# Attention decoder block on eight cores: input and output in halves, bias rows as spread loads, new instruction orders

### Which function is being tuned?

```python
x1 = layernorm(x, g1, b1);  q, k, v = split(x1 @ sa_wqkv)
res = x + merge(softmax(mask_causal_pad(q @ k.T * scale)) @ v) @ sa_wproj + sa_bproj
xq, xs = layernorm(res, g2, b2), layernorm(y, g2, b2)
k2, v2 = split(xs @ ed_wkv);  q2 = xq @ ed_wq
res2 = res + merge(softmax(q2 @ k2.T * scale) @ v2) @ ed_wproj + ed_bproj
h = relu(layernorm(x, g3, b3) @ ff_w1 + ff_b1)
x2 = res2 + h @ ff_w2 + ff_b2
# second layer, one head of 256
q1, k1, v1 = x2 @ Wq.T + bq, y @ Wk.T + bk, y @ Wv.T + bv
out = softmax(where(mask == 0, -1e9, q1 @ k1.T)) @ v1 + x2
```

### What does the change do?

x is loaded as rows 0 to 55 on SyncE's queue and rows 56 to 111 on ScalarE's; the channel vectors (`cols`) go from first on ScalarE's queue to second on SyncE's. The bias rows are loaded with one row read for all 112 partitions, and `rows_s` and its evictions are gone. Two fillers lose one matmul of two each. The last product, its add and its store are done in two halves of 128 columns; the second half is stored by SyncE and the first by ScalarE. The load order, the orders of all engines and the bank table are new.

```diff
-WARM = (4, 3, 2, 2, 2, 2, 2)
+WARM = (4, 3, 2, 1, 1, 2, 2)
 PE_ORDER = """
-    warm.0 warm.1 cT warm.2 warm.3 x_T.1 x_T.0 pad_s warm.4 k.0 q.0 q.1 k.1 sa_s.0 sa_s.1 sa_s.2 sa_s.3
-    rows_s.0 rows_s.1 k1.1.0 k1.1.1 k1.0.0 k1.0.1 sa_t.1 sa_t.0 v sa_t.3 sa_t.2 up.6 sa_rT.0 up.1 sa_v.0
-    sa_v.2 sa_v.3 sa_v.1 sa_rT.1 up.4 proj.0 proj.1 y_T.0 y_T.1 up.2 up.7 up.3 up.0 k2.0.0 r_T.0 r_T.1 k2.0.1
-    q2.0 v2.1 x_s.0 up.5 k2.1.0 v2.0 q2.1 dn.0 x_s.1 v2.2 k2.1.1 dn.1 dn.2 x_s.2 x_t.1.0 x_t.0.2 v1.0 x_rT.0
-    x_t.0.0 x_t.0.3 x_t.1.3 dn.3 x_s.3 x_t.0.1 x_t.1.1 x_t.2.2 x_t.2.3 x_t.1.2 x_v.0 x_t.2.1 x_t.3.1 x_t.2.0
-    x_t.3.0 x_t.3.3 res_T x_rT.1 x_t.3.2 x_v.1 x_v.2 x_v.3 proj2.0 proj2.1 s1_o warm.5 q1.0 q1.1 s1.0 s1.1
-    v1.1 v1.2 pT.0 r2 pT.1 out.0 out.1 warm.6""".split()
+    warm.0 warm.1 cT warm.2 warm.3 x_T.0 x_T.1 pad_s warm.4 k.0 q.0 q.1 k.1 sa_s.0 sa_s.1 sa_s.2 sa_s.3
+    k1.1.0 k1.1.1 k1.0.0 k1.0.1 sa_t.1 v1.0 sa_t.0 v sa_t.2 sa_t.3 sa_rT.0 sa_v.0 sa_v.1 sa_v.2 sa_v.3
+    sa_rT.1 proj.0 up.5 proj.1 up.6 y_T.0 y_T.1 up.0 up.1 up.3 k2.0.0 r_T.0 r_T.1 k2.0.1 q2.0 q2.1 up.7 x_s.0
+    k2.1.0 v2.0 k2.1.1 up.4 up.2 x_t.0.2 x_t.0.0 x_s.2 x_t.0.3 dn.0 x_t.0.1 v2.1 dn.1 x_s.1 x_t.2.2 v2.2 dn.2
+    x_t.1.3 x_t.2.1 dn.3 x_s.3 x_v.0 x_t.2.0 x_t.1.1 x_t.1.0 x_t.1.2 x_t.3.3 x_t.2.3 x_t.3.0 x_t.3.1 x_t.3.2
+    res_T x_rT.1 x_rT.0 x_v.1 x_v.2 x_v.3 proj2.0 proj2.1 warm.5 s1_o q1.0 q1.1 s1.0 s1.1 v1.1 v1.2 pT.0 pT.1
+    r2 out.1.0 out.0.0 out.1.1 out.0.1 warm.6""".split()
...
 DVE_ORDER = """
...
-    x_te.1.1 x_rx.1 x_te.2.0 x_te.2.1 x_te.2.2 x_rTe.1 x_ae.0 x_ae.1 x2T s1_f q1_e.1 s1_mx v1_e.1 pT_e.0
-    v1_e.2 l1_r r2b fin""".split()
...
+    x_rb.1 x_te.3.1 x_rTe.0 x_te.3.2 x_ae.0 x_ae.1 x2T s1_f q1_e.1 s1_mx pT_e.0 r2b v1_e.2 l1_r fin.1 fin.0""".split()
...
 LOADS = """
-    x wqk.0 wqk.1 wkT yT y wv w1 wproj wkv2 mask wq2 wproj2 w2 wvT wqT""".split()
+    x wqk.0 wqk.1 yT wkT y wvT wv wproj w1 ba wkv2 wproj2 wq2 mask wqT bv w2""".split()
...
                 if s == "x":
-                    load("x", x_in[:, :], x)
+                    load("x", x_in[0:T // 2, :], x[0:T // 2, :])
+                    load("cols", col_rows[:, :], cols)
...
+                if s in ("ba", "bv"):
+                    n = ("ba", "bv").index(s)
+                    load(s, brow[:, n, :], rows_d[n:n + 1, :].to_broadcast([T, C]))
...
-            sp.wait_ge(result_set, 1)
-            sp.dma_start(out, result[:, :]).then_inc(stored, 16)
-            sp.wait_ge(stored, 16)
+            sp.wait_ge(result_set[1], 1)
+            sp.dma_start(out[:, P:C], result[:, P:C]).then_inc(stored, 16)
+            sp.wait_ge(stored, 32)
...
-            act.dma_start(col_rows[:, :], cols).then_inc(loaded["cols"], 16)
+            act.dma_start(x_in[T // 2:T, :], x[T // 2:T, :]).then_inc(loaded["x"], 16)
             act.dma_start(padu[:, :], pad).then_inc(loaded["pad"], 16)
-            act.dma_start(row_in[:, :], rows_d).then_inc(loaded["rows"], 16)
...
+            act.wait_ge(result_set[0], 1)
+            act.dma_start(out[:, 0:P], result[:, 0:P]).then_inc(stored, 16)
...
-                    dve.scalar_tensor_tensor(out=result[:, :], in0=t[0:T, 0:C], scalar=l1rs[:, :], in1=r2b[:, :],
-                                             op0=ALU.mult, op1=ALU.add).then_inc(result_set, 1)
+                    dve.scalar_tensor_tensor(out=result[:, P * n:P * n + P], in0=t[0:T, 0:P], scalar=l1rs[:, :],
+                                             in1=r2b[:, P * n:P * n + P], op0=ALU.mult, op1=ALU.add)\
+                       .then_inc(result_set[n], 1)
...
-                if kind == "rows_s":
-                    once.wait_ge(ones_set, 2)
-                    once.wait_ge(loaded["rows"], 16)
-                    t = opened(s)
-                    mm(t[0:T, 0:C], ones_f[:, :], row_in[:, C * n:C * n + C], start=True, stop=True)\
-                        .then_inc(filled[where[s]], 1)
...
-                        last = mm(t[0:T, 0:C], p1T[:, j, :], v1[:, j, :], start=(j == 0), stop=(j == NJ - 1))
+                        last = mm(t[0:T, 0:P], p1T[:, j, :], v1[:, j, P * n:P * n + P], start=(j == 0), stop=(j == NJ - 1))
```

More of the change, by code:

```diff
@@ L46 @@
-    x_t.3.0 x_t.3.3 res_T x_rT.1 x_t.3.2 x_v.1 x_v.2 x_v.3 proj2.0 proj2.1 s1_o warm.5 q1.0 q1.1 s1.0 s1.1
-    v1.1 v1.2 pT.0 r2 pT.1 out.0 out.1 warm.6""".split()
-ACT_ORDER = """
[L50 to L54, removed]
@@ L56 @@
-DVE_ORDER = """
[L57 to L61, removed]
-    x_te.1.1 x_rx.1 x_te.2.0 x_te.2.1 x_te.2.2 x_rTe.1 x_ae.0 x_ae.1 x2T s1_f q1_e.1 s1_mx v1_e.1 pT_e.0
-    v1_e.2 l1_r r2b fin""".split()
+    warm.0 warm.1 cT warm.2 warm.3 x_T.0 x_T.1 pad_s warm.4 k.0 q.0 q.1 k.1 sa_s.0 sa_s.1 sa_s.2 sa_s.3
@@ new lines @@
+    r2 out.1.0 out.0.0 out.1.1 out.0.1 warm.6""".split()
+ACT_ORDER = """
+    chan x1T.0 x3T.0 sa_m.3 sa_m.1 q_e.0 sa_x.1 sa_x.0 sa_x.2 sa_x.3 k1_e.0 sa_rb.0 v_e sa_te.3 sa_rTe.0 y_hat.2
+    k1_e.1 y_hat.0 v1_e.0 xsT.0 up_e.6 xsT.1 up_e.5 up_e.3 up_e.0 xqT.0 q2_e.1 x_x.0.1 x_x.0.2 x_x.0.3
+    x_x.0.0 v2_e.0 x_te.0.2 up_e.2 x_te.0.0 x_x.2.2 x_x.2.0 x_x.2.3 x_x.2.1 up_e.7 x_te.0.1 x_te.0.3 x_x.1.3
+    v2_e.2 x_x.1.2 x_x.1.1 x_x.1.0 x_rb.0 x_te.1.3 x_x.3.3 x_x.3.1 x_x.3.0 x_x.3.2 x_te.1.2 x_te.1.0 x_te.3.3
+    x_rTe.1 x_te.3.0 pre2 q1_e.0 s1_x.0 s1_x.1 v1_e.1 pT_e.1""".split()
@@ new lines @@
+DVE_ORDER = """
+    x_st x_ag x_ep x_hat pad_b x1T.1 hide sa_m.0 x3T.1 sa_m.2 k_e.0 q_e.1 k_e.1 sa_mx.1 sa_mx.2 sa_mx.0
+    sa_mx.3 sa_u.3 y_st sa_rx.0 y_ag sa_te.1 sa_te.0 sa_sm.3 y_ep sa_te.2 sa_rx.1 sa_rb.1 sa_ae.0 y_b
+    sa_rTe.1 sa_ae.1 y_hat.1 res r_st r_ag r_ep r_hat xqT.1 k2_e.0 q2_e.0 x_mx.0.1 x_mx.0.2 x_mx.0.3 x_mx.0.0
+    up_e.1 k2_e.1 up_e.4 x_mx.2.2 x_mx.2.0 x_mx.2.3 x_mx.2.1 v2_e.1 x_mx.1.3 x_mx.1.1 x_mx.1.2 x_mx.1.0
+    x_te.2.1 x_te.2.2 x_rx.0 res2 x_mx.3.3 x_mx.3.1 x_mx.3.0 x_te.2.0 x_mx.3.2 x_te.1.1 x_te.2.3 x_rx.1
+    x_rb.1 x_te.3.1 x_rTe.0 x_te.3.2 x_ae.0 x_ae.1 x2T s1_f q1_e.1 s1_mx pT_e.0 r2b v1_e.2 l1_r fin.1 fin.0""".split()
@@ L65 @@
 POOL_ORDER = """
-    x_rs y_rs xb sa_rb.1 r_rs x_rb.0""".split()
+    x_rs y_rs xb r_rs""".split()
 LOADS = """
-    x wqk.0 wqk.1 wkT yT y wv w1 wproj wkv2 mask wq2 wproj2 w2 wvT wqT""".split()
+    x wqk.0 wqk.1 yT wkT y wvT wv wproj w1 ba wkv2 wproj2 wq2 mask wqT bv w2""".split()
 BANKS = [t.split() for t in (
[8 rows of a table removed]
[8 rows of a table added]
 )]
@@ L136, in build_program @@
     cols = given("cols", [NVEC, P])
-    rows_d = given("rows", [1, 2 * C])
+    rows_d = given("rows", [2, C])
     weights = {n: given(n, [P, w]) for n, w in (
@@ L161, in build_program @@
         ffb1 = chan_all[:, 10 * CC:NVEC]
-        row_in = sb("row_in", [1, 2 * C])
         brow = sb("brow", [T, 2, C])
@@ L181, in build_program @@
         ones_b = sb("ones_b", [1, T], BF16)
-        ones_f = sb("ones_f", [1, T])
         half = sb("half", [P, 1])
@@ L252, in build_program @@
         loaded = {n: sem(f"{n}_loaded") for n in (
-            "x", "y", "yT", "wqk.0", "wqk.1", "cols", "pad", "mask", "rows", *weights)}
+            "x", "y", "yT", "wqk.0", "wqk.1", "cols", "pad", "mask", "ba", "bv", *weights)}
         warm_set, ident_zeroed, ident_set, half_set = (sem(n) for n in ("warm_set", "ident_zeroed", "ident_set", "half_set"))
@@ L274, in build_program @@
         s1_max_set, l1p_set, l1sum_set, l1rs_set = (sem(n) for n in ("s1_max_set", "l1p_set", "l1sum_set", "l1rs_set"))
-        result_set, stored = sem("result_set"), sem("stored")
+        result_set, stored = [sem(f"result_set_{c}") for c in range(CC)], sem("stored")
         x_max_nth = {}
@@ L325, in _ @@
             pool.memset(ones_b[:, :], 1.0).then_inc(ones_set, 1)
-            pool.memset(ones_f[:, :], 1.0).then_inc(ones_set, 1)
             pool.memset(vaug[:, :, :].rearrange("p (g e) w -> p g (e w)", e=2)[:, :, D:2 * W - D], 0.0)\
@@ L351, in _ @@
                     pool.tensor_tensor(bsum[:, :], chan[:, BED, :], chan[:, BF2, :], ALU.add).then_inc(bsum_set, 1)
-                    once.wait_ge(loaded["x"], 16)
-                    once.wait_ge(emptied[where["rows_s.0"]], cleared["rows_s.0"])
+                    once.wait_ge(loaded["x"], 32)
+                    once.wait_ge(loaded["ba"], 16)
                     pool.tensor_tensor(xb[:, :], x_in[:, :], brow[:, 0, :], ALU.add).then_inc(xb_set, 1)
@@ L373, in _ @@
                 n = int(args[0]) if args else 0
-                if kind == "rows_e":
-                    t = f"rows_s.{n}"
-                    act.copy(brow[:, n, :], take(t)[0:T, 0:C]).then_inc(emptied[where[t]], 1)
                 if kind in ("sa_rb", "x_rb"):
@@ L535, in _ @@
                 n = int(args[0]) if args else 0
-                if kind == "rows_e":
-                    t = f"rows_s.{n}"
-                    dve.tensor_copy(brow[:, n, :], take(t)[0:T, 0:C]).then_inc(emptied[where[t]], 1)
                 if kind in ("sa_rb", "x_rb"):
@@ L727, in _ @@
                     t = take("r2")
```

(26 more changed lines are left out.)

### Where does the old version spend its time?

The page is one execution under the profiler, slowest core; times in us unless marked ns, Lnnn a source line. Parts: engine busy times, 40 slices in busy tenths (PEclk is TensorE's granted clock), DMA queues, the critical chain, the costliest instruction groups (busy, mean ns, idle before and its releaser), DMA issues.

```text
span 57.3 us, 1225 instructions; the slowest of 8 cores (56.8 to 57.3 us)
## 1 busy us (share of the span) xinstructions
PE 53.4 (93%) x446; PEld 38.3 (67%) x447; DVE 34.6 (60%) x100; ACT 30.6 (53%) x103; POOL 4.9 (9%) x19
## 2 busy tenths in 40 slices
PE   1999999999999999999999999999999999998930
PEld 0324499666898797656957747866988987587700
DVE  3554495799996482206847927979949215245530
ACT  0640392399999169842953943972989601134000
POOL 5512000000290003000000020000000000000000
PEclk9999999999999999999999999999999999999999
DMA  0598999999999996000000000000000000000002
GB/s 0 170 127 184 299 297 244 363 350 323 285 279 376 384 279 254 21 6 0 0 11 0 0 0 0 0 0 0 0 0 0 11 0 0 0 0 0 0 1 79
DMA packets 2461, 6.23 MB, mean 109 GB/s; under 512 B 302, under 2 KB 666, under 8 KB 2200
## 3 DMA queue, kind: packets, MB, share of 16 engines
q1 hardware_dynamic: 2410, 6.15, 36.5%
q10 hardware_dynamic: 46, 0.02, 0.1%
HBM read 6.05 MB, written 0.11 MB: 107 GB/s over the span
## 4 chain that ended last, share of the span: by engine, by line
PE 92%; DVE 2%; issue 1%
PE psum L773 13%; PE psum L948 10%; PE psum L912 9%; PE psum L788 7%; PE psum L926 6%; PE psum L941 6%; PE psum L897 5%; PE psum L889 5%; PE psum L960 4%; PE psum L784 3%; PE psum L843 3%; PE psum L1010 3%; PE psum L991 3%; PE psum L969 2%; PE psum L832 2%; PE psum L865 2%
## 5 line engine op out<-in xcount | busy, mean ns | idle before, releaser
L473 ACT ACTIVATE x_p<-psum,x_neg 112x375 f32<-112x375 f32 x16 | 9.0, 577 | 3.4 <-DVE x_neg L694 3.4
L694 DVE TENSOR_REDUCE x_neg<-psum 112x1 f32<-112x375 f32 x16 | 7.7, 542 | 4.8 <-PE psum L941 4.7
L948 PEld LDWEIGHTS psum<-identf,x_p 112*125 112x125 f32 x48 | 5.6, 188 | 1.4 <-issue 1.3
L948 PE MATMUL psum<-identf,x_p 112*125 112x112 f32 x48 | 6.5, 281 | 0.0
L788 PE MATMUL psum<-warm 128*128 128x512 bf16 x13 | 5.1, 512 | 0.1
L478 ACT COPY x_pT<-psum 125x336 f32<-125x336 f32 x8 | 3.3, 442 | 3.3 <-PE psum L948 3.3
L421 ACT ACTIVATE sa_p<-psum,sa_neg 112x112 f32<-112x112 f32 x12 | 4.1, 379 | 1.5 <-DVE sa_neg L621 1.5
L773 PE MATMUL psum<-x3T,w_sb 128*128 128x112 f32 x32 | 4.5, 278 | 0.0
L773 PEld LDWEIGHTS psum<-x3T,w_sb 128*128 128x128 f32 x32 | 4.0, 194 | 0.5 <-issue 0.5
L926 PE MATMUL psum<-w_sb,hT 128*112 128x256 f32 x16 | 4.0, 384 | 0.0
L699 DVE COPY x_pT<-psum 125x336 f32<-125x336 f32 x8 | 3.8, 501 | 0.1
(11 more groups left out here) (148 smaller groups left out, 94.5 us busy)
## 6 DMA issues: line engine op xcount, KB each, us to landing
w_sb<-w SPq DMA_DIRECT2D x2, 1024.0 KB, 12.5
wqk_sb<-wqk SPq DMA_DIRECT2D x2, 256.0 KB, 4.1
wproj_sb<-wproj SPq DMA_DIRECT2D x2, 256.0 KB, 11.0
wkv_sb<-wkv SPq DMA_DIRECT2D x1, 512.0 KB, 11.8
yT_sb<-yT SPq DMA_DIRECT2D x1, 375.0 KB, 6.8
y_in<-y SPq DMA_DIRECT2D x1, 336.0 KB
wkT_sb<-wkT SPq DMA_DIRECT2D x1, 256.0 KB, 5.7
wv_sb<-wv SPq DMA_DIRECT2D x1, 256.0 KB, 7.5
```

The costliest lines, as they stand in the source:

```text
L473: act.activation(x_p[:, n, p, :], psum[0:T, where[t], 0:J], ACT.Exp, bias=x_neg[:, n, p:p + 1], accum_out=x_sum[:, n // 2, h:h + 1]).then_ ...
L694: dve.tensor_reduce(x_neg[:, n, p:p + 1], take(f"x_s.{n}.{p}")[0:T, 0:J], AX.X, ALU.max, negate=True)\
L948: last = tr(t[0:JC, T * j:T * j + T], x_p[:, n, p, JC * j:JC * j + JC], identf[0:T, 0:T])
```

### How fast was the old version?

| | |
|---|---|
| median of 3 runs | 59.41 us (59.29 to 59.81) |
| the profiled execution: its own time | 59.12 us |
| its span on the slowest core | 57.3 us (cores 56.8 to 57.3) |
| busy: TensorE matmul, weight load | 53.4 us (93%), 38.3 us (67%) |
| busy: VectorE, ScalarE, GpSimd | 34.6, 30.6, 4.9 us |
| granted TensorE clock | 0.997 to 1.000 on every core |
| DMA | 6.23 MB; engines busy from 1.5 to 23 us |

### What was expected?

The matmul engine's queue, 93% busy, was taken as the bound. Gains 0.96 + 0.45 + 0.1 = 1.5 us, less 0.2 for small waits, gave 59.4 - 1.3 = 58.1 us, range 57.3 to 59.0.

### Faster or slower?

New time over old: 0.9865, so faster.

The changed kernel takes 0.9865 of the time of the kernel before (95% interval 0.982 to 0.991), which from 59.4 us is 58.6 us: 0.8 us faster. In ten of its 15 executions one core or several ran 1 to 3 us behind the rest, and these are not in the ratio; with them the median is 59.77 us, against 59.40 before.

A forecast was written before the change was run, and what follows sets the result against it.

The forecast's parts named there:

- The matmul queue as the bound: Where the change acts, the matmul engine's queue, busy 93%, bounds the kernel; work taken out shortens the run nearly one for one.
- a data wait that opens in the gap: Exception to the one-for-one gain: a data wait opening in place of work taken out of the matmul queue.
- The bias rows, 0.96 us: Before k1: four bias-row matmuls leave TensorE, 1.02 us, next work starting 0.96 us after them; gain 0.96 us.
- One filler less, 0.45 us: Ahead of the transposes of x: one of four fillers goes; it held the transposes, worth 0.45 us.
- The end, 0.1 us: Last product, add and store in halves: earlier store, add perhaps 0.2 us shorter, against more weight loads; gain 0.1 us.
- 0.2 us given back for small waits: New load order and fewer fillers in the self-attention: 0.2 us loss allowed for small new waits.
- the way to the other side: Early stage and cross-attention: late key weights or softmax each idle TensorE a microsecond, 60.0 us; slower by over 1%: 0.06.
- The softmax that the bias rows used to cover: Early stage and reordered cross-attention: a softmax formerly covered by the bias rows comes too late, costing a microsecond of idle TensorE.
- Halving x "for nothing": Opening loads: x in halves may arrive earlier, counted as no gain since x is already ahead of the fillers.

### Why was the prediction right in its direction and 0.5 us too hopeful?

Forecast were 58.1 us, 1.3 less than before; measured were 58.6 us, 0.8 less. The main cause of the outcome: about 1.5 us of gain was there, and the new load order took about 0.6 of it back. The change puts the transposed context ahead of the key weights; the first product that needs both then waits for the key weights, 1.1 us on the slowest core, and with those two loads alone swapped back the kernel took 57.9 us, 0.9755 of the time before (0.972 to 0.979), against 0.9865 (0.982 to 0.991). Two other variants that keep the context first measured 0.9822 and 0.9831, so the order may cost 0.4 rather than 0.65 us; that it costs something is shown.

- **The matmul queue as the bound, with work taken out of it shortening the run nearly one for one.** This step failed. The profile's page has TensorE 93% busy and almost no waits, but in the self-attention ScalarE was just as full, busy 6.90 to 6.99 of the 7.00 us from 11 to 18. With only the bias rows' matmuls taken out of the kernel before, 0.96 us of queue, the time stayed the same (ratio 1.0012, 0.998 to 1.004): the softmax on VectorE and ScalarE held the next products, and on half of the cores so did a bias row that came late. The prediction made an exception for a data wait that opens in the gap, but gave back only 0.2 us for it; here the waits took all of the 0.96. The Trainium skill, Perfetto Trace Analysis, section Identifying the Most-Contended Engine, says that matmul busy share is no good measure of how near a kernel is to its limit, and points to the matmul work done against the peak and to the weight-load share; here matmul busy is 93% and weight load 67%, and the run without the four matmuls agrees that 93% was not a limit of its own.
- **The bias rows, 0.96 us.** Put back by matmul into the changed kernel they cost the mean core 0.4 us and the slowest nothing (0.9881 against 0.9865), since there they only fill the wait for the key weights. That wait is new: before, k1 started at 10.86 us on the mean core and the later of its inputs landed at 9.6; now the queue reaches it sooner and the load comes at 10.3. What the removal is worth without that wait was not run.
- **One filler less, 0.45 us.** The transposes of x did start 0.38 us earlier, but the projections behind them only 0.06: four of eight cores then waited 0.2 to 0.9 us for their weights. With the fillers of before put back, the transposes started as early (5.54 us against 5.59) and the kernel was no slower (0.9831, 0.979 to 0.987), so not even the 0.38 us is shown to be the filler's.
- **The end, 0.1 us.** Too small: 0.35 us, of which the halves are 0.33 by the kernel with the end in one piece. I had set the saved part of the add against more weight loads. The last product takes as long in twelve matmuls as in six (1.53 and 1.55 us), and what I left out is the store: from issue to landing 1.6 us for 56 KB on each of two queues, against 1.9 us for 112 KB on one.
- **0.2 us given back for small waits.** The place was right, the size not: the way to the other side that the prediction named, key weights too late by a microsecond, did happen on the slowest core, and it cost part of the gain and not more. The softmax that the bias rows used to cover, which the prediction named with it, showed in the old order only: from k1 to the output projection the kernel before took 7.7 us and without the rows' matmuls 8.4 to 9.3, but the changed kernel, with other products in that stretch, took 7.2 to 7.4.
- **Halving x "for nothing".** Right as far as x goes; normalised x is 0.17 us earlier in the slowest cores' timelines and nothing waited for it. But the channel vectors behind it on SyncE's queue delay the query-key weights, which land at 7.0 to 7.3 us on the mean core with that entry and at 6.5 to 6.8 without it. With x and the channel vectors loaded as before, the ratio is 0.9822 (0.977 to 0.987), which leans to a loss of a few tenths and does not settle it.

Left open: which of the new orders gives the 0.14 us between k1 and the last product, why the same bytes are complete later with the context ahead of the key weights, and what the bias rows' removal is worth once that wait is gone.

### What carries over to other kernels?

Before counting matmuls out of a full queue as gain, follow the other engines' chain in that stage: the work may be a cover, and the next softmax or load takes its place. Count each engine's busy time in that stretch alone; the share over the whole run (ScalarE 53% here) hides a stage in which it is full. When the opening gets shorter, look up for each early load when it lands on every core, not only the slowest one of the profile; the core whose load comes last sets the time. Test the order of two neighbouring loads by itself: here it was worth 0.4 to 0.65 us of the slowest core's time, where the fillers and the bias rows brought nothing that could be measured.

### What did the hardware show?

- **A small load behind a large one on another queue.** The 14 KB of channel vectors, issued on ScalarE's queue 0.16 us after the first of two 256 KB weight loads on SyncE's, held TensorE until 6.95 us on the slowest core; issued on SyncE's queue 0.41 us ahead of those loads, they were there before TensorE asked at 4.29. On the other cores they came at 5.1 to 7.1 us in the first case. The Trainium skill, DMA: Bandwidth & Descriptors, section Issuing engines are not separate DMA queues, says that loads from different engines run on the same 16 DMA engines and interleave; this run agrees, and shows that the second queue is no way past the first.
- **The clock after a long wait.** In the kernel with the end in one piece, core 4 of the profiled execution waited 1.25 us for the query-key weights, behind its last filler, with TensorE idle from 6 to 7 us. Then the granted clock fell from 1.00 to 0.50, that is from 2.4 to 1.2 GHz, and the sixteen projections took 3.41 us where they take 2.01. Windows of that core:

```profile
6.00:7.00 1.00, 0.00 (x0) 0.00 (x0) 0.90 (x4) 1.00 (x3) 0.00 (x0) 1.00 0.95 343
7.00:8.00 1.00, 0.81 (x5) 0.84 (x6) 0.60 (x2) 0.13 (x1) 0.00 (x0) 0.77 0.94 329
8.00:9.00 1.00, 1.00 (x7) 1.00 (x6) 0.27 (x1) 0.08 (x1) 0.00 (x0) 0.50 1.06 323
```

  and its timeline, where the wait stands:

```profile
5.54 0.39 PE L782 MATMUL psum<-warm 128*128 128x512 bf16 x1
7.19 3.41 PE L767 MATMUL psum<-x1T,wqk_sb 128*128 128x112 f32 x16 [1.25 <-DMA wqk_sb<-wqk]
```

  The columns of the windows are the stretch, its length, busy time of PE, PEld, DVE, ACT and POOL, granted clock, DMA share and GB/s. Core 1 of the same execution waited 1.2 us and kept its clock. With only the channel vectors moved to ScalarE's queue, the seven cores that waited 0.9 to 2.7 us for them ran the projections in 3.4 to 3.7 us, and the one that waited 0.7 us in 2.01; on the slowest of them the granted clock is recorded as 1.00 from 6 to 13 us all the same. So the start-to-start times of like matmuls are the surer sign, and a late load can cost its wait and then as much again. The Trainium skill, TensorE: Matmul & The Clock Gate, Part 1, has the gate at one of two rates by how busy the engine was; the 0.50 and 1.00 here agree.
